# Moving C's product of some scan halves to GpSimd, and GpSimd's scaling to ScalarE

### What is the reference?

```python
dA = exp(dt[..., None] * A)
dBu = dt[..., None] * Bm[:, :, None, :] * u[..., None]
def step(h, inp):
    dA_t, dBu_t, C_t = inp
    h = dA_t * h + dBu_t
    y = einsum('bdn,bn->bd', h, C_t)
    return (h, y)
...
y = y + u * Dp
y = y * silu(z)
```

### What does the change do?

In units 0, 4, 13, 15, 16, 17, 19 and 23 (POOL_C) the scan of the first half writes its result into `ring` in SBUF instead of `states` in PSUM, DVE leaves out its product with C for that half, and POOL does it in place in the same buffer, ahead of its input for the unit two later. The second half stays as it was. PE waits for POOL's product where it waited for DVE's. ACT may overwrite the half's PSUM when the scan is done.

ACT takes over from POOL, for chunks 2 to 7, the scaling of the angles (slot 18), the turns (slot 23) and the rounding (in two additions, slots 0 and 1 of the next chunk); POOL keeps the addition of the bias (slot 20). ACT also takes the scaling of h2 (slot 8) and x3 (slot 17) in the form x*r + (-m*r); POOL computes the three columns -m*r (`shift` at slot 7, `shift3` at slot 15). The last chunk's norms stay on DVE.

```diff
+POOL_C = (0, 4, 13, 15, 16, 17, 19, 23)
...
+        def act_angle(act, c):
+            act.wait_ge(ids_in, 32 * c + 32)
+            act.wait_ge(fa.sem, fa.after("lin", c - 1))
+            act.wait_ge(fv.sem, fv.after("res3", c - 1))
+            for s in range(2):
+                for t in range(2):
+                    o = act.activation(theta[:, s, t, :], w_tau[:, s, :], ACT.Copy, scale=taus[:, 2 * s + t:2 * s + t + 1])
+            o.then_inc(fp.sem, 1)
+        def pool_bias(gp, c):
+            gp.wait_ge(fp.sem, fp.after("scaled", c))
+            for s in range(2):
+                o = gp.tensor_tensor(theta[:, s], theta[:, s], b_tau[:, s, :].unsqueeze(1).to_broadcast([128, 2, D]), ALU.add)
+            o.then_inc(fp.sem, 1)
+        def act_turn(act, c):
...
+            for s in range(2):
+                o = act.activation(turns[:, s], theta[:, s], ACT.Identity, scale=1.0 / TWO_PI, bias=quarter[:] if s == 0 else 0.0)
...
+            act.activation(turns[:], turns[:], ACT.Identity, bias=magic[:, 0:1]).then_inc(fp.sem, 1)
...
+            act.activation(turns[:], turns[:], ACT.Identity, bias=magic[:, 1:2]).then_inc(fp.sem, 1)
...
-            wait(gp, scan_ok, 2 * (U - AHEAD) + 1)
+            first_scanned(gp, c, w - AHEAD)
...
                 v.wait_ge(da_ok, 2 * U + i + 1)
+                if w in POOL_C and i == 0:
+                    v.tensor_tensor_scan(x_in, h_in, x_in, 0.0, ALU.mult, ALU.add).then_inc(hc_ok, 1)
+                    continue
                 v.tensor_tensor_scan(h_in, h_in, x_in, 0.0, ALU.mult, ALU.add).then_inc(scan_ok, 1)
-                v.wait_ge(scan_ok, 2 * U + i + 1)
+                v.wait_ge(scan_ok, scans(c, w, i))
                 v.tensor_tensor(x, h, half_of(crep[:, ng], i), ALU.mult).then_inc(hc_ok, 1)
+        def pool_product(gp, c, w):
+            d, o, ng = unit(w)
+            x = half_of(ring[:, w % NRING], 0)
+            gp.wait_ge(hc_ok, 2 * (U2 * c + w) + 1)
+            gp.tensor_tensor(x, x, half_of(crep[:, ng], 0), ALU.mult).then_inc(hp_ok, 1)
...
-                if i % HALF == 0:
+                if i == 0 and w in POOL_C:
+                    pe.wait_ge(hp_ok, pool_halves(c, w) + 1)
+                elif i % HALF == 0:
...
+        def pool_shift(gp, c, name):
+            gp.wait_ge(qa.sem, qa.after(name, c))
+            alone(gp)
             for t in range(NT):
-                o = eng.tensor_scalar(h2[:, t, :], h2[:, t, :], qmv[:, t, 0:1], qrs[:, 1, t:t + 1], ALU.subtract, ALU.mult)
+                o = gp.tensor_scalar(qsh[:, t:t + 1], qmv[:, t, 0:1], qrs[:, 1, t:t + 1], -1.0, ALU.mult, ALU.mult)
+            o.then_inc(qp.sem, 1)
+        def act_h2(act, c):
+            act.wait_ge(qp.sem, qp.after("shift", c))
+            for t in range(NT):
+                o = act.activation(h2[:, t, :], h2[:, t, :], ACT.Identity, bias=qsh[:, t:t + 1], scale=qrs[:, 1, t:t + 1])
...
-        FETCH = {10: ["load"], 14: ["pstat"], 19: ["phase"], 23: ["turns"]}
-        FRONT = {2: ["reduce"], 3: ["rows"], 6: ["sin"], 7: ["img", "embed", "embed_rs"], 9: ["x1"], 10: ["xT", "xT_out"]}
+        FETCH = {10: ["load"], 14: ["pstat"], 18: ["angle"], 20: ["bias"], 23: ["turn"]}
+        FRONT = {0: ["magic"], 1: ["round"], 2: ["reduce"], 3: ["rows"], 6: ["sin"], 7: ["img", "embed", "embed_rs"], 9: ["x1"], 10: ["xT", "xT_out"]}
...
-        BACK = {2: ["out01"], 3: ["out01_add"], 4: ["out2"], 5: ["out2_add"], 6: ["rs"], 7: ["h2_norm"], 11: ["h2"],
-                14: ["stat3"], 15: ["rs3"], 16: ["x3"], 18: ["x3T0"], 19: ["x3T0_out"], 20: ["x3T1"], 21: ["x3T1_out"],
+        BACK = {2: ["out01"], 3: ["out01_add"], 4: ["out2"], 5: ["out2_add"], 6: ["rs"], 7: ["shift"], 8: ["h2_norm"], 11: ["h2"],
+                14: ["stat3"], 15: ["rs3", "shift3"], 17: ["x3"], 18: ["x3T0"], 19: ["x3T0_out"], 20: ["x3T1"], 21: ["x3T1_out"],
...
             for w in range(U2):
+                if w in POOL_C:
+                    yield "product", c, w
                 if w + AHEAD < U2:
                     yield "ahead", c, w + AHEAD
```

More of the change, by code:

```diff
@@ L111, in build_mamba @@
         halfpi = sb("halfpi", [128, 1])
+        quarter = sb("quarter", [128, 1])
+        magic = sb("magic", [128, 2])
         ptok = sb("ptok", [128, PD])
@@ L215, in build_mamba @@
         fv = Steps(sem("front_dve"), "pstat paggr pneg res1 res2 res3 clamp img txt1 txt2 txt3 hstat haggr x1")
-        fp = Steps(sem("front_pool"), "scaled theta turn round")
+        fp = Steps(sem("angles"), "scaled theta turn magic round")
         fa = Steps(sem("front_act"), "lnp rsp sin lin lnh rsh")
@@ L220, in build_mamba @@
         qv = Steps(sem("back_dve"), "stat aggr stat3 aggr3")
-        qp = Steps(sem("back_pool"), "norm gain h2 x3")
+        qp = Steps(sem("back_norm"), "shift norm gain h2 shift3 x3")
         qa = Steps(sem("back_act"), "ln rs ln3 rs3")
@@ L608, in sp_spread @@
                 wait(sp, hc_ok, 2 * last_use)
+                by_pool = [w for w in POOL_C if w // UD == 1 - d and w % NG == ng]
+                if by_pool:
+                    alone(sp)
+                    wait(sp, hp_ok, pool_halves(c - 1 + d, by_pool[-1]) + 1)
             alone(sp)
@@ L621, in half_of, with pool_halves, scans, first_scanned @@
             return t[:, HALF * i:HALF * i + HALF].rearrange("p n t -> p (n t)")
+        def pool_halves(c, w):
+            return len(POOL_C) * c + sum(x < w for x in POOL_C)
+        def scans(c, w, i):
+            return (2 * U2 - len(POOL_C)) * c + 2 * w + i + 1 - sum(x <= w for x in POOL_C)
+        def first_scanned(eng, c, w):
+            if w % U2 in POOL_C:
+                wait(eng, hc_ok, 2 * (U2 * c + w) + 1)
+            else:
+                wait(eng, scan_ok, scans(c, w % U2, 0) - (0 if w >= 0 else 2 * U2 - len(POOL_C)))
         def act_decay(act, c, w):
@@ L939, in dve_setup @@
             v.memset(halfpi[:], math.pi / 2)
+            v.memset(quarter[:], 0.25)
+            v.memset(magic[:, 0:1], MAGIC)
+            v.memset(magic[:, 1:2], -MAGIC)
             v.memset(mask[:], 1.0).then_inc(set_dve, 1)
@@ L1089, in plan @@
             if first:
-                put({0: FETCH[10] + FETCH[14] + FETCH[19] + FETCH[23]}, 0, 1, 0)
+                put({0: ["load", "pstat", "phase", "turns"]}, 0, 1, 0)
             if fetch:
@@ L1208, in _ @@
                 "kept": lambda e, c, k: pool_kept(e, c),
+                "product": pool_product,
                 "ahead": pool_input,
                 "gate": lambda e, c, k: pool_gate(e, c, *k),
-                "h2_norm": lambda e, c, k: None if at_end(c) else scale_h2(e, c),
+                "bias": lambda e, c, k: pool_bias(e, c),
+                "shift": lambda e, c, k: None if at_end(c) else pool_shift(e, c, "rs"),
                 "h2": lambda e, c, k: None if at_end(c) else gain_h2(e, c),
-                "x3": lambda e, c, k: None if at_end(c) else norm_x3(e, c),
+                "shift3": lambda e, c, k: None if at_end(c) else pool_shift(e, c, "rs3"),
             })
@@ L1237, in _ @@
                 "y_out": lambda e, c, k: act_y(e, c, *k),
+                "angle": lambda e, c, k: act_angle(e, c),
+                "turn": lambda e, c, k: act_turn(e, c),
+                "magic": lambda e, c, k: None if at_once(c) else act_magic(e, c),
+                "round": lambda e, c, k: None if at_once(c) else act_round(e, c),
+                "h2_norm": lambda e, c, k: None if at_end(c) else act_h2(e, c),
+                "x3": lambda e, c, k: None if at_end(c) else act_norm_x3(e, c),
                 "rs": lambda e, c, k: act_rs(e, c),
```

29 lines of the change are left out of this document (22 added, 7 removed).

### Where does the old version spend its time?

How to read it: one execution, slowest core, us unless ns; L and a number is a source line. 1 busy time by engine, 2 the same in 40 slices (tenths; PEclk the granted TensorE clock), 3 DMA queues, 4 the chain that set the end, 5 groups by cost and what they waited for, 6 DMA issues and landing times. The chain is left out here.

```text
span 1732.5 us, 23265 instructions
## 1 busy us (share of the span) xinstructions
PE 1453.3 (84%) x6746; PEld 967.1 (56%) x6747; DVE 1333.4 (77%) x1536; ACT 833.2 (48%) x1871; POOL 1077.8 (62%) x634
## 2 busy tenths in 40 slices
PE   6787796989789788968888896988681899999997
PEld 4444453545445444534544453544351889999996
DVE  4599999999999999999999999999977122222222
ACT  2565656666575665666565556666530111111111
POOL 2476786887787688768676886767841233434343
PEclk9898998999899899989899897999885999999999
DMA  3413214141322314041313313132204767767772
GB/s 94 165 47 128 98 58 147 36 146 47 135 78 83 116 70 147 28 152 47 110 65 116 134 33 129 53 128 76 85 3 139 263 197 202 223 201 223 201 223 57
DMA packets 67203, 202.78 MB, mean 117 GB/s; under 512 B 17838, under 2 KB 29852, under 8 KB 67132
## 3 DMA queue, kind: packets, MB, share of 16 engines
q1 hardware_dynamic: 54410, 184.89, 30.6%
q0 software_dynamic: 12144, 16.13, 4.9%
q10 hardware_dynamic: 578, 0.99, 0.1%
HBM read 189.95 MB, written 12.03 MB: 117 GB/s over the span
## 5 line engine op out<-in xcount | busy, mean ns | idle before, releaser
L651 POOL TENSOR_TENSOR ring<-dtu,brep 128x1536 f32<-128x1536 f32 x191 | 657.5, 3447 | 265.4 <-DVE states L670 168.4
L682 PE MATMUL py<-ring,ident 128*128 128x384 f32 x1536 | 600.7, 540 | 130.7 <-ACT yg L695 110.2
L670 DVE TENSOR_TENSOR_SCAN states<-states,ring 128x768 f32<-128x768 f32 x384 | 673.6, 1754 | 19.2 <-ACT states L636 8.5
L682 PEld LDWEIGHTS py<-ring,ident 128*128 128x128 f32 x1536 | 312.8, 211 | 391.0 <-issue 140.4
L636 ACT ACTIVATE states<-dt_,aneg 128x376 f32<-128x376 f32 x768 | 406.3, 560 | 0.1
L672 DVE TENSOR_TENSOR ring<-states,crep 128x768 f32<-128x768 f32 x384 | 367.6, 957 | 13.2
L633 ACT ACTIVATE states<-zero_cols 128x16 f32<-128x16 f32 x384 | 70.6, 184 | 407.9 <-DVE ring L672 404.9
L1490 DVE COPY yidx<-place 128x1 int32 (+1 forms) x56 | 8.5, 154 | 250.9 <-DMA out_tokens<-ys,yidx 250.8
L1424 POOL DMA_INDIRECT xs<-x_scratch,yidx x56 | 55.5, 991 | 221.8 <-DVE yweight L1496 192.3
L1467 ACT ACTIVATE act_g<-gate 128x768 f32<-128x768 f32 x55 | 44.6, 811 | 307.1 <-PE up L1461 307.1
L471 PE MATMUL pf<-xT,wxz 97*128 97x384 f32 (+1 forms) x384 | 150.0, 530 | 26.9 <-ACT zs L486 25.9
(11 more groups left out here) (235 smaller groups left out, 1711.2 us busy)
## 6 DMA issues: line engine op xcount, KB each, us to landing
brep<-b_c_rows SPq DMA_DIRECT2D x64, 768.0 KB, 4.1
crep<-b_c_rows SPq DMA_DIRECT2D x64, 768.0 KB, 5.9
w<-in_w SPq DMA_DIRECT2D x55, 768.0 KB, 4.4
rest<-in_w_rest SPq DMA_DIRECT2D x55, 384.0 KB, 4.8
wd<-in_wd SPq DMA_DIRECT2D x8, 576.0 KB, 7.2
ptok<-in_p_tok SPq DMA_DIRECT2D x8, 384.0 KB, 6.9
pT<-in_p_T SPq DMA_DIRECT2D x7, 384.0 KB, 7.1
out_tokens<-h SPq DMA_DIRECT2D x8, 288.0 KB, 2.2
```

The costliest lines, as they stand in the source:

```text
L651: gp.tensor_tensor(ring[:, w % NRING], dtu[:, d, o, :].unsqueeze(1).to_broadcast([128, GN, T]), brep[:, ng], ALU.mult).then_inc(dbu_ok, 1)
L670: v.tensor_tensor_scan(h_in, h_in, x_in, 0.0, ALU.mult, ALU.add).then_inc(scan_ok, 1)
L682: mm = pe.matmul(py[:, 0:T], ident[:], ring[:, w % NRING, i, :], start=(ng == 0 and i == 0), stop=False)
```

### How long did it take before?

| what | value |
|---|---|
| median of 3 runs (lowest, highest) | 1731.7 us (1730.59, 1732.05) |
| profiled execution: its own time, its span | 1734.24 us, 1732.5 us |
| busy share of the span: PE, DVE, ACT, POOL | 84%, 77%, 48%, 62% |
| scan (line 670), 384 times | 673.6 us on DVE |
| product with C (line 672), 384 times | 367.6 us on DVE |
| input (line 651), 191 times | 657.5 us on POOL |

### What happened to the run time?

Faster: a run takes 1.6% less time than it did.

The changed kernel took 1700.08 us (median of 4 runs, 1698.5 to 1704.93) where the kernel before took 1731.14 on the same chip (4 runs, 1728.02 to 1732.05): a ratio of 0.9837, 95% interval 0.9822 to 0.9852. The profiled execution took 1704.93 us, with a span of 1703.2, against 1732.5 before: 29.3 us less.

The account below looks back on a forecast made before the run. DVE was taken as the bound. 63.4 - 20.8 - 6.0 - 4.9 - 2 = 29.7 us saved gave 1704.5 against the profiled execution, 1702 as median; forecast 1692 to 1712, 8 in 10 within 1674 to 1726.

Parts of the forecast that it names:

- slot 21: Slots 15 to 21: POOL's chain ends last, holding `steps`; 3.25 us paid back in chunks 0 to 5, sum 20.8 us.
- slot 7 with chunk 0's start: POOL 1.4 late when `embed` begins: 0.7 in 7 chunks, 4.9 us; chunk 0 loses about 2 more.
- slot 2: POOL's product and inputs last until 16.1, holding `reduce`: loss 0.85, in 7 chunks 6.0 us.
- DVE's waits for ACT: ACT's six steps a chunk cost nothing, as the decay one unit ahead covers them; over 30 us waiting for `states` means wrong.
- cut, 64 products: DVE loses the first half's product in 64 units: 0.99 us a unit, 63.4 us, at least 55.7.
- the rival of the slower scan: The scan into SBUF is slower, half way to 2.74 or more: 1712 to 1735 us, chance 0.10.
- The upper bound: DVE's scan into SBUF takes at most 2.74 us, by columns from 686 ns for 192; then the saving is nil.
- POOL's product: A POOL product of 768 columns takes 1.81 us, bounds 1.72 and 2.80.
- the slower rival: POOL's chain stretches because a product costs 2.80 like line 357: 12 us slower, 1744, chance 0.12.
- the rival in which POOL keeps up: Shorter products (1.72) and POOL's waits absorb the lateness, `steps` isn't held: 1670 to 1690 us, chance 0.22.
- The shift: POOL's three columns of a `shift` cost about three fixed costs, 0.6 us in all, bounds 0.5 and 2.98.

### Why the prediction came out as it did

The forecast was 1702, the measurement 1700.08, and against the profiled execution 1704.5 stood beside 1704.93. The mechanism and the large terms were right. That the sum came out so close is in part luck: slot 21 was sized 2.5 us too high, slot 7 with chunk 0's start 0.9 too high, slot 2 1.6 too low, and a term that was put at nothing, DVE's waits for ACT, took 2.6.

| term | predicted us | measured us | from |
|---|---|---|---|
| cut, 64 products | 63.4 | 63.4 | 64 x 0.99; scan to scan 1.66 as forecast |
| slot 21 | -20.8 | -18.3 | line 627 40.3 - 25.2 = 15.1, and 3.2 of DVE waiting for POOL at unit 21's first scan |
| slot 2 | -6.0 | -7.6 | line 399 17.0 - 9.4 |
| slot 7 and chunk 0's start | -4.9 - 2 | -6.0 | line 436 9.2 - 3.7 (1.9 of it in chunk 0), and 0.5 of DVE waiting for POOL in chunk 0 |
| DVE's waits for ACT | 0 | -2.6 | waits for `states` 8.5 to 11.1 |
| sum | 29.7 | 28.9 | first part 29.7 less, span 29.3 less |

The kernel before also waited 1.0 us for POOL in chunk 1, which is gone and isn't in the sum.

**The cut.** The scan into SBUF takes 1.749 us, forecast 1.754, which refutes the rival of the slower scan. The upper bound, 2.74 from a scan of 192 columns, was far off because it scaled the whole 0.686 with the columns: from 0.686 for 192 to 1.749 for 768 it is 1.85 ns a column, which leaves 0.33 that doesn't grow, an estimate from these two.

**POOL's product.** 1.815 us, forecast 1.81 from a line through two other lengths; line 357, the basis of the slower rival, is another kind of operation and was no guide. The Trainium skill's page "GPSIMD Engine Reference", section "Engine selection", puts this work on VectorE. Here POOL's product takes 1.815 / 0.957 = 1.9 times DVE's, near that page's 1.96 (section "Elementwise — side-by-side cycle accounting"). The 1.88 us that the prediction worked out with that factor lie below the 2.3 from which its slower rival was to decide, so the page's price didn't speak for that rival. The move still pays, because DVE was the bound and POOL had the time. By which of the two it goes is decided per place: without the eight products of unit 19 the first part was 10.9 us shorter.

**Slots 15 to 21.** Right in mechanism: POOL's inputs there have no waits, `steps` ends 1.22 us behind POOL's last one and unit 22 starts 3.80 behind it, as before. From unit 13's first scan to unit 22's, chunk 3 took 55.88 us before and 54.14 after, 1.74 less where 1.7 was forecast. The prediction placed the whole loss in `steps`; in chunks 2 to 5 0.8 us of it shows as a wait of unit 21's first scan for POOL's input. That refutes the rival in which POOL keeps up, and the experiments without unit 19 and with the bias in slot 13 show the cause: shorten POOL's chain by 1.96, and DVE's operation is 1.88 shorter. In chunks 2 to 5 the loss was 3.3 to 3.4 us each, forecast 3.25; it was over-sized in chunks 0, 1 and 6, where line 627 grew by 1.56, 2.46 and 0.71 for 3.25, 3.25 and 1.3.

**What was costed at nothing.** The prediction asked what ACT's six new steps would cost, and in the places that the change gave them these didn't lengthen the waits: the kernel with the scaling alone has all six and waited 5.6 us for `states`, the kernel with the products alone has none and waited 13.3. What was missed is that DVE comes earlier, while ACT's older steps take as long as before. The first scan of unit 16 in chunk 0, before and after:

```profile
176.94 1.76 DVE L670 TENSOR_TENSOR_SCAN states<-states,ring 128x768 f32<-128x768 f32 x1 [0.79 <-ACT states L636]
```

```profile
180.29 1.76 DVE L725 TENSOR_TENSOR_SCAN ring<-states,ring 128x768 f32<-128x768 f32 x1 [1.81 <-ACT states L690]
```

The wait grew by 1.02 us, about the 0.99 that unit 15's product gave DVE. ACT has a row of older steps there, from 173.85 to 178.97 after the change, with two table loads of 1.28 us among them. With the scaling alone the wait is 0.79 again, with the products alone 1.80. In chunk 6 the same scan waits 1.10, 2.12, 1.10 and 2.12 us.

The shift was priced at 0.6 and took 0.72 to 1.06; the turns at 0.9 at most, and took 0.600 + 0.507:

```profile
L389 ACT ACTIVATE turns<-turns,magic 128x768 f32<-128x768 f32 x6 | 5.6, 935 | 0.0
...
L384 ACT ACTIVATE turns<-theta,quarter 128x384 f32<-128x384 f32 x6 | 3.6, 600 | 0.0
L384 ACT ACTIVATE turns<-theta 128x384 f32<-128x384 f32 x6 | 3.0, 507 | 0.0
```

**Open.** The traces have a wait of 2.4 to 2.8 us at the first scan of chunks 3, 4 and 5, which are the second to fourth pass of the hardware loop, and of no other chunk, before the change too; it is put to "issue" in some and to POOL's `ring` in others, so it was left out of what is said of POOL. What ends it wasn't tried.

### What carries over to other kernels?

When work moves from the engine that bounds a stage to one that shares something with it, count per slot, not per kernel: the same product wins 0.99 us where the helper has a pause and loses more than that where the helper's chain already ends last. Look for the payback in the mean durations of operations that the change doesn't touch, because a stalled operation counts as busy. A part of a change that gains little alone (here 2.9 us) can be what turns the other part from a loss of 25.9 into a gain, so test parts both ways before one is dropped.

### What did the runs show of the hardware?

- The exclusion between DVE and POOL is mutual and goes by who starts first; the prediction priced a wait of DVE's alone. A lead of 0.04 us decided it, and the input of POOL then took 4.23 us instead of 3.44. One of the prediction's own rows had this side too: the input of 4.07 us in the earlier trace rows ended 3.29 us behind an operation of `reduce` that had begun 0.17 us ahead of it. The Trainium skill's page "SBUF — State Buffer", section "Who interferes with whom", says that the ports which the two engines share are an exclusive lock and that issue order decides who blocks, and names two SBUF inputs on VectorE against a GpSimd operation that reads SBUF; the traces agree (0.958 or 3.33 us for the same product).
- The scan with one PSUM and one SBUF input is as fast with its result in SBUF (1.749 us in the mean) as in PSUM (1.752), and with POOL's products beside it none of the 64 took longer than 1.758.
- The gather on POOL that was issued while DVE executed the first operation of `steps` took 2.02 to 2.12 us in chunks 0 to 5 of both kernels with the gathers in slot 21, where the next one of the same line took 1.03 or 1.04. In chunk 3 it ended 0.88 us behind that operation (654.01 and 653.13), its own length less 0.16, so it looks like the same exclusion; that wasn't tried by itself.
